# Row maximum taken by half, in a window-attention kernel on eight cores

**Profiler page.** One profiled execution on the slowest core, in us unless ns is written; L12 is line 12 of the kernel. 1 busy time (PEld: TensorE's weight loads), 2 busy tenths in 40 slices (PEclk: granted clock), 3 DMA queues, 4 the chain that ended last, 5 costly groups with the idle time before them and its releaser, 6 DMA issues.

```text
span 708.2 us, 37928 instructions; the slowest of 8 cores (704.4 to 708.2 us)
## 1 busy us (share of the span) xinstructions
PE 687.5 (97%) x15452; PEld 602.7 (85%) x15452; DVE 650.9 (92%) x1355; ACT 641.9 (91%) x1441; POOL 571.7 (81%) x641
## 2 busy tenths in 40 slices
PE   4799999999999999999999999999999999999997
PEld 4688888888888888888888888888888888888885
DVE  4699999999999999999999999999999999999997
ACT  1599999999999999999999999999999999999995
POOL 2488898888987988878888888878898797888862
PEclk8799999999999999999999999999999999999999
DMA  8410120111111111111111111000000000001111
GB/s 222 114 33 4 40 71 7 47 50 32 51 49 36 41 49 44 39 50 47 30 51 44 37 51 54 16 26 26 16 26 25 27 15 26 27 27 48 38 39 58
DMA packets 22463, 30.67 MB, mean 43 GB/s; under 512 B 4839, under 2 KB 21144, under 8 KB 22296
## 3 DMA queue, kind: packets, MB, share of 16 engines
q1 hardware_dynamic: 21176, 27.86, 13.2%
q10 hardware_dynamic: 1120, 0.40, 0.2%
HBM read 15.36 MB, written 12.85 MB: 40 GB/s over the span
## 4 chain that ended last, share of the span: by engine, by line
PE 79%; DVE 10%; issue 3%; POOL 3%; DMA 2%; ACT 2%; ACTq 0%; SPq 0%; DVEq 0%
PE low_banks L857 14%; PE low_banks L828 13%; PE low_banks L843 12%; PE o_banks L873 11%; PE q_bank L889 10%; PE q_bank L816 5%; PE q_bank L819 3%; POOL probs L340 3%; PE q_bank L817 3%; PE k_bank L816 2%; PE k_bank L819 2%; PE k_bank L817 2%; DVE sums L744 2%; DVE neg_max L682 2%; DVE logits L690 2%
## 5 line engine op out<-in xcount | busy, mean ns | idle before, releaser
L340 POOL TENSOR_TENSOR probs<-probs,inv_sums 128x392 f32<-128x392 f32 x255 | 211.7, 852 | 104.5 <-DVE inv_sums L752 104.4
L744 DVE TENSOR_REDUCE sums<-probs 128x8 f32<-128x392 f32 x256 | 136.2, 532 | 17.9 <-ACT probs L535 13.5
L690 DVE TENSOR_TENSOR logits<-low_banks,neg_max 128x392 f32<-128x392 f32 x256 | 132.7, 560 | 4.4
L843 PE MATMUL low_banks<-ident,probs 113*113 113x113 f32 x1024 | 128.3, 265 | 1.3
L843 PEld LDWEIGHTS low_banks<-ident,probs 113*113 113x113 f32 x1024 | 122.7, 178 | 7.3 <-POOL probs L340 3.5
L535 ACT ACTIVATE probs<-logits 128x392 f32<-128x392 f32 x256 | 124.4, 546 | 3.2 <-DVE logits L690 2.5
L485 POOL TENSOR_TENSOR xn_lo<-xn,xn_hi 128x392 fp32r<-128x392 f32 x128 | 121.3, 948 | 6.3 <-ACT xn_hi L568 6.3
L682 DVE TENSOR_REDUCE neg_max<-low_banks 128x16 f32<-128x784 f32 x128 | 123.1, 962 | 1.5
L828 PE MATMUL low_banks<-k_pair,q_t 64*49 64x98 f32 x4096 | 115.4, 250 | 0.7 <-ACT k_pair L548 0.5
L543 ACT COPY probs_t<-low_banks 128x392 f32<-128x392 f32 x256 | 111.8, 484 | 4.6 <-PE low_banks L843 4.1
L366 POOL TENSOR_SCALAR xn<-x1r,cur_mean_B,cur_rstd_B 128x392 f32<-128x392 f32 x64 | 109.3, 1707 | 1.3 <-issue 1.3
(11 more groups left out here) (104 smaller groups left out, 1214.6 us busy)
## 6 DMA issues: line engine op xcount, KB each, us to landing
out<-y_t SPq DMA_DIRECT2D x63, 196.0 KB, 3.6
xr<-in_x SPq DMA_DIRECT2D x56, 206.5 KB, 3.5
xr<-in_x SPq DMA_DIRECT2D x8, 295.0 KB, 3.8
bias_tab<-in_bias_rev SPq DMA_DIRECT2D x49, 0.8 KB
mask_tab<-in_mask SPq DMA_DIRECT2D x1, 392.0 KB, 8.7
w_qkv_B<-in_qkv_w_B SPq DMA_DIRECT2D x1, 192.0 KB, 7.5
w_qkv_A<-in_qkv_w_A ACTq DMA_DIRECT2D x1, 192.0 KB, 6.0
out<-y_t SPq DMA_DIRECT2D x1, 112.0 KB, 1.7
```

Source lines behind the costliest of these rows:

```text
L340: return engine.tensor_tensor(heads, heads, inv, ALU.mult)
L690: nc.vector.tensor_tensor(logits[:, half], pair_scores(half).rearrange("p (j h k) -> p j h k", h=2, k=N), top, ALU.add).then_inc(shifted, 1)
L744: nc.vector.tensor_reduce(sums[:, 2 * half:2 * half + 2, :].rearrange("p h j -> p (h j)"), heads_of(st, half).rearrange("p h j k -> p (h j ...
L843: last = nc.tensor.transpose(pt_banks[0:PAIR_ROWS, half, b * 128:b * 128 + PAIR_ROWS], probs[st.n % 2][0:PAIR_ROWS, 2 * half + h, 2 * pp:2 ...
```

**Timings so far.**

| what | value |
|---|---|
| time, median of 3 runs | 709.45 us (709.34 to 709.47) |
| the profiled execution | 709.96 us, span 708.2 us on its slowest core (704.4 to 708.2) |
| busy share of the span | TensorE 97%, VectorE 92%, ScalarE 91%, GpSimd 81% |
| chain that ended last, by engine | PE 79%, DVE 10%, issue 3%, POOL 3%, DMA 2%, ACT 2% |
| TensorE clock granted | 0.99 over the span, 1.00 from 60 to 690 us |
| row maxima that start from 60 to 700 us | 122, so 5.25 us per step |
| VectorE busy, 380 to 540 us | 149.6 of 160 us |

**Reference program.**

```python
xw = window_partition(group_norm(x))              # (windows, 49, 128)
q, k, v = split(xw @ qkv_w + qkv_b)
attn = einsum('whqd,whkd->whqk', q, k) * scale
attn = softmax(attn + (mask or rel_bias), axis=-1)  # over 49 keys
out = einsum('whqk,whkd->whqd', attn, v) @ proj_w + proj_b
x = x + window_reverse(out)
```

**Change tried.** The row maximum is taken in two instructions, one for each half (two heads, 8 rows per partition, 392 elements), and the subtraction of each half stands directly behind its own maximum. The count that the subtraction waits for follows. The work on each element stays the same.

```diff
--- before.py
+++ after.py
@@ -675,16 +675,16 @@
                     scores = pair_scores(slice(0, 2)).rearrange("p b (j c) -> p b j c", c=2 * N)
                     nc.vector.tensor_tensor(scores, scores, table, ALU.add).then_inc(biased, 1)
 
-            def row_max(st):
+            def row_max(st, half):
 
                 at_least(dve, biased, st.n + 1)
-                scores = pair_scores(slice(0, 2)).rearrange("p b (r k) -> p b r k", k=N)
-                nc.vector.tensor_reduce(neg_max[:, :, :, :].rearrange("p b j h -> p b (j h)"), scores,
+                nc.vector.tensor_reduce(neg_max[:, half].rearrange("p j h -> p (j h)"),
+                                        pair_scores(half).rearrange("p (r k) -> p r k", k=N),
                                         AX.X, ALU.max, negate=True).then_inc(max_done, 1)
 
             def subtract_max(st, half):
 
-                at_least(dve, max_done, st.n + 1)
+                at_least(dve, max_done, 2 * st.n + half + 1)
                 top = neg_max[:, half]
                 top = bass.AP(top.tensor, top.offset, [top.ap[0], [2, PAIRS], [1, 2], [0, N]])
                 nc.vector.tensor_tensor(logits[:, half], pair_scores(half).rearrange("p (j h k) -> p j h k", h=2, k=N),
@@ -754,8 +754,9 @@
 
             def step(u, before, prev, cur, nxt, after, later):
                 if cur is not None:
-                    row_max(cur)
+                    row_max(cur, 0)
                     subtract_max(cur, 0)
+                    row_max(cur, 1)
                     subtract_max(cur, 1)
                 if before is not None and before.n < LAST - 2:
                     add_residual(before)
```

**Forecast.** All engines in step, TensorE busy almost throughout with 79% of the chain; about 21 us added on VectorE, about as much free, transposes about 2 us more: 711.5 us, from 708.8 to 716.5.

**After the run.** Run time went up by 0.99%.

| what | before | after |
|---|---|---|
| time, median | 709.46 us (4 runs) | 716.42 us (4 runs, 716.03 to 717.63) |
| ratio to before | | 1.0099, 95% interval 1.0086 to 1.0111 |
| span of the profiled execution, slowest core | 708.2 us | 714.6 us |
| VectorE busy, 60 to 690 us | 594.8 us | 603.1 us |
| chain that ended last | PE 79%, DVE 10% | PE 76%, DVE 14% |

The account below looks back on a forecast made before the run.

Parts of the forecast that it names:

- The added VectorE time: VectorE's maxima and subtractions: 2.20 us per strip against 2.04, stated as 0.17 us more, about 21 us over 128 strips.
- the first exponential's early input: ScalarE's first exponential: logits ready 0.4 us sooner, mattering little, as ScalarE waited only 2.5 us in all for logits.
- The rival outcome: Earlier first exponential fills VectorE's idle time before the sums, up to 11.9 us: 708 us; faster by over 0.2%: 0.10.
- how much the pauses absorb: VectorE's 11.9 us of waits before the sums and perhaps 20 us of small gaps: about as much free as added.
- The small labelled wait: TensorE's transposes waiting for GpSimd's scaling, 11 times, 2.9 us in all: expected to double or so, about 2 us more.

**Why the prediction was right in direction and short in size.**

**The main cause.** The kernel became 7.0 us slower because VectorE got 0.186 us more work per strip, 23.8 us in all, and part of it reached TensorE: sums, inverted sums and GpSimd's scaling of the probabilities came later, and in strips where VectorE has no pause ahead of the sums the transposes of the probabilities had to wait for them. About 0.12 of the 0.186 us comes from the order, one more subtraction that is held until the maximum in front of it has ended, and about 0.06 from the split itself. With both maxima ahead of both subtractions, the same four instructions, the kernel took 708.75 us, 0.18% less than before; with each subtraction directly behind its own maximum it took 716.42, 0.99% more.

**The added VectorE time: right, slightly small.** The prediction said 0.17 us per strip: 2.20 us for the two pairs against 2.04 us before, which is rather 0.16. The traces show 0.186. It took its parts from the right places: a reduction of half the size, and the difference between a neighbour that depends and one that does not. The two differ by about 0.12 us: a dependent instruction starts 0.03 to 0.04 us after the recorded end of the one before, an independent one 0.08 to 0.09 us before it. The page "VectorE: DVE Perf Modes" of the Trainium skill, section "The DRAIN you can't avoid", says that the next instruction does not start until the pipeline has emptied, and that one which is not held starts earlier. The independent neighbours here agree with the second sentence; the dependent ones wait for the count that their maximum raises at its end. Its section "Rules for kernel authors" advises to keep the number of instructions low rather than that of semaphores. The 0.06 us that the second maximum costs agree with that, but the larger part is decided by the order: the number of instructions was equal in the two orders, and the times were 7.7 us apart.

**That the first exponential's early input would not help: right.** The prediction found ScalarE busy with its own queue. In strip 75, mean of the 8 cores, the first exponential began 0.21 us after its logits were ready before the change and 0.62 us after: the 0.4 us by which they came sooner were lost in that queue. The rival outcome, 708 us through a quicker first exponential, did not come. An extra instruction of 0.213 us whose result nothing reads, put behind the subtractions of the kernel before, which left the logits where they were, gave 717.83 us and cost 1.09%, in proportion to the change's 0.99%; so the early half bought nothing that can be measured.

**The step that missed is how much the pauses absorb.** The prediction set 21 us of added work against 11.9 us of waits before the sums and some 20 us of small gaps, took most as swallowed, and gave the transposes "about 2 us more". Measured, the added work was 23.8 us and 7.0 us showed, 6.5 us of it at the transposes. The measured 716.42 us lies at the very end of the stated range, 708.8 to 716.5 us, and no sum of the prediction leads there, so that the range held is luck. VectorE did use its waits, 11.9 us down to 2.7. But two things were missed. First, a pause helps only in the strip and on the path that it lies in. The prediction found 0.38 us of pause in every second strip and set it against the added time of two. But where a strip has no pause between its maxima and its sums, its 0.19 us went on to the transposes, which had between 0 and 0.2 us to spare, and held TensorE; the pause of the next strip comes too late for that. From strip 16 to 84 the delay at the transposes stood in 38 of 69 strips, and 34 of these had no pause. In the other four, one in every 16 strips, GpSimd waited for the inverted sums of the strip before (1.23 us before, 1.41 after) and then worked without a pause through group statistics and normalisation until the transposes needed its result. Second, an average of pauses mixes stages. From step 16 to 84, with a statistics instruction on VectorE in nearly every step and a pause in 30 of 69 strips, 12.8 us were added and 5.26 showed; from 85 to 110, with fewer statistics and a pause in 22 of 26 strips, 4.8 were added and 0.09 showed. The sum should have been made by stage, with the released engine followed to its next pause.

**The small labelled wait misled.** The prediction scaled up 2.9 us of waits that the profile put down to GpSimd's scaling. In the kernel after, this row grew by 0.7 us only, while the row with "issue", a wait for which the profile names no cause, went from 2.0 to 5.5 us for the same transposes. Where such a wait was followed up, it ended 0.12 us after the scaling that the kernel makes the transposes wait for: it was a wait for GpSimd.

**That the length of VectorE's work decides** is shown from both sides. With the change kept and the statistics shortened by 0.20 us in each strip that has one (half of their input left out), the kernel took 708.25 us, 0.20% less than before. With the kernel before and VectorE loaded by 0.383 us a strip through such an instruction, it took 732.92 us, 23 us more: about half of 49 us showed, against 0.3 for the smaller loads. The price per us is higher with the larger load, as one expects when the pauses have run out. That larger load was an instruction that GpSimd also held up, so its share is rough.

**What to carry to other kernels.**

When VectorE is near full, put an independent instruction between a reduction and the one that reads it: two maxima and then two subtractions cost 0.23 us less per strip here than the two pairs. Before counting idle time as room, ask in which strip, on which path and in which stage it lies, and follow the engine that is released until it next stands still. An earlier result is worth something only if its reader is waiting for it.

**What the runs showed of the hardware that was not expected.**

An addition on VectorE of 128x128 elements with both operands in SBUF, put behind the subtractions of the kernel before, took 0.28 us undisturbed and up to 1.04 us beside GpSimd. Of 1,024 such fillers on 8 cores, 448 took over 0.3 us. 408 of these overlapped GpSimd's subtraction `xn_lo`, an instruction with two SBUF operands, and they all ended 0.145 to 0.154 us after it. The other 40 started 0.16 to 0.18 us after the beginning of GpSimd's normalisation, a tensor_scalar of 1.7 us, and took 0.66 us. Another 448 started 0.55 us or more after the beginning of that normalisation and stayed short. A reduction with one SBUF operand in the same place took 285 to 292 ns in all 1,024 cases. The page "SBUF — State Buffer" of the Trainium skill, section "Who interferes with whom", says that a VectorE instruction with two SBUF inputs contends with a GpSimd instruction that reads SBUF, and that a tensor_reduce never does. The trace agrees for the subtraction and the reduction. For the normalisation, which reads SBUF too, it agrees only near the beginning; later in it the measured 0.28 us decides, and there was no wait. Why the later part leaves VectorE alone was not tested.
